# A message-passing layer: the first matrix product on two partition ranges, its second product on 64 rows, and the summed index innermost

### What does this kernel compute?

```python
h = relu(edge_feat @ W1 + b1)                 # 53125 x 32 @ 32 x 64
w = (h @ W2 + b2).reshape(e, 4, 8, 8)         # 64 x 256
s_e, v_e = s[src], v[src]                     # 8 scalars, 8 vectors of 3
m0 = ALPHA * (einsum('ei,eio->eo', s_e * sh0, w_000) + C110 * einsum('eim,em,eio->eo', v_e, sh1, w_110))
m1 = ALPHA * (einsum('ei,em,eio->eom', s_e, sh1, w_011) + einsum('eim,eio->eom', v_e * sh0, w_101))
out0, out1 = segment_sum(m0, dst), segment_sum(m1, dst)   # + self interaction, residual
```

### What was edited?

Two copies of the first weight matrix stand on the diagonal of a 64 x 128 block: three tiles of edges lie in partitions 0 to 31, two in 32 to 63, and one product over 375 columns replaces those over 500 and 125. The relu is one instruction on 128 partitions. The second product runs on 64 rows, of the upper or the lower half in turn, and its bias, which was a 65th row, comes from a second product with three bfloat16 parts of it, computed in the kernel at the start. The columns of the second weight matrix are reordered at the start, so that the sum over i reads neighbours. The products read the gathered scalars directly, with the first harmonic multiplied in after the sum, and the gather waits for the products as well.

```diff
--- before.py
+++ after.py
@@ -30,6 +30,8 @@
 GROUPS = TILES // GROUP
 GEDGES = GROUP * TILE
 WINDOW = 48
+UPPER = 3
+WIDTH = UPPER * TILE
 BODY = 2
 BODIES = GROUPS // BODY
 USES = [(GROUPS + 1) // 2, GROUPS // 2]
@@ -91,9 +93,15 @@
 
 
 
-        w1 = sb("w1", [128, HID0])
-        b1 = sb("b1", [HID0, 1])
+        w1 = sb("w1", [128, 2 * HID0])
+        b1 = sb("b1", [2 * HID0, 1])
+        w2_raw = sb("w2_raw", [128, WCOLS])
+        b2_raw = sb("b2_raw", [1, WCOLS])
         w2 = sb("w2", [128, WCOLS])
+        bias_left = sb("bias_left", [1, WCOLS])
+        bias_parts = sb("bias_parts", [1, PARTS, WCOLS], BF16)
+        bias_rows = sb("bias_rows", [128, WCOLS], BF16)
+        bias_ones = sb("bias_ones", [128, TILE], BF16)
...
@@ -131,11 +139,11 @@
         inv_deg = sb("inv_deg", [ROWS, NODES])
 
         gath = [sb(f"gath{s}", [128, GROUP, FEAT]) for s in range(2)]
-        ef = [sb(f"ef{s}", [128, GEDGES]) for s in range(2)]
-        hid = [sb(f"hid{s}", [128, GEDGES]) for s in range(2)]
+        ef = [sb(f"ef{s}", [128, WIDTH]) for s in range(2)]
+        hid = [sb(f"hid{s}", [128, WIDTH]) for s in range(2)]
         dprod = sb("dprod", [TILE, GROUP, 3, MUL])
-        z_av = [sb(f"z_av{s}", [TILE, GROUP, FEAT]) for s in range(2)]
-        z_sd = [sb(f"z_sd{s}", [TILE, GROUP, 2, MUL]) for s in range(2)]
+        z_v = [sb(f"z_v{s}", [TILE, GROUP, 3 * MUL]) for s in range(2)]
+        z_d = [sb(f"z_d{s}", [TILE, GROUP, MUL]) for s in range(2)]
         distance = [sb(f"distance{s}", [TILE, GROUP, WINDOW]) for s in range(2)]
         prod = sb("prod", [TILE, GROUP, PATHS, MUL, MUL])
         msg = [sb(f"msg{s}", [TILE, GROUP, ROWS]) for s in range(2)]
@@ -159,8 +167,10 @@
         weights_ps = [psum[:TILE, 0:5, :].rearrange("p k n -> p (k n)")[:, s * GROUP * WCOLS:(s + 1) * GROUP * WCOLS]
                       .rearrange("p (t n) -> p t n", t=GROUP) for s in range(2)]
         SHARED = [GROUP - 1, 0]
-        FIRST = (GROUP - 1) * TILE
-        hid_ps = [(0, FIRST, psum[:HID0, 5, 0:FIRST]), (FIRST, GEDGES, psum[:HID0, 6, 0:TILE])]
+        UPPER_FIRST = [GROUP - UPPER, 0]
+        LOWER_FIRST = [0, UPPER]
+        ROW_ORDER = [[2, 0, 3, 1, 4], [1, 3, 2, 4, 0]]
+        hid_ps = [psum[:, 5 + s, 0:WIDTH] for s in range(2)]
         window_ps = psum[0:ROWS, 7, 0:WINDOW]
 
 
...
@@ -317,6 +331,10 @@
                 sp.dma_start(si[MUL * (m + 1):MUL * (m + 2), MUL + m:MUL + m + 3 * MUL - 2:3], si1_in,
                              allow_slow_non_contiguous=True).then_inc(par_in, 16)
             sp.dma_start(columns[:, :], columns_in.broadcast_to([128, COUNTS])).then_inc(par_in, 16)
+            sp.wait_ge(bias_split, 5)
+            for k in range(PARTS):
+                for half in (0, HID0):
+                    sp.dma_start(bias_rows[half + k:half + k + 1, :], bias_parts[:, k, :]).then_inc(bias_in, 16)
             n_pass = passes(sp)
             sp.wait_ge(zeroed, 1)
 
@@ -324,7 +342,11 @@
                 i, n, s, use, _, third = group(0)
                 if third:
                     sp.wait_ge(hid_summed, n - 1)
-                sp.dma_start(ef[s][0:FEAT, :], ef_t_in[:, bass.ds(i * GEDGES, GEDGES)]).then_inc(ef_in[s], 16)
+                sp.dma_start(ef[s][0:FEAT, :], ef_t_in[:, bass.ds(i * GEDGES + UPPER_FIRST[s] * TILE, WIDTH)]
+                             ).then_inc(ef_in[s], 16)
+                sp.dma_start(ef[s][FEAT:2 * FEAT, 0:GEDGES - WIDTH],
+                             ef_t_in[:, bass.ds(i * GEDGES + LOWER_FIRST[s] * TILE, GEDGES - WIDTH)]
+                             ).then_inc(ef_in[s], 16)
 
             def end(group, j):
                 sp.wait_ge(added[0], (j + 1) * GROUPS)
@@ -345,17 +367,17 @@
             gps.memset(eps[:, :], EPS).then_inc(eps_ready, 1)
             gps.memset(si[:, :], 0.0).then_inc(si_zeroed, 1)
...
@@ -369,6 +391,7 @@
                 if third:
                     pool.wait_ge(d_read, n - 1)
                     pool.wait_ge(factors_ready, n - 1)
+                    pool.wait_ge(weights_read, n - 1)
                 pool.wait_ge(table_in[0], 16)
                 pool.nop(nofuse=True)
                 for t in range(GROUP):
@@ -419,9 +442,12 @@
             nc.scalar.activation(eps_root[:, :], eps[:, :], ACT.Sqrt)
 
             act.wait_ge(zeroed, 1)
-            act.dma_start(w1[0:FEAT, :], w1_in).then_inc(par_in, 16)
-            act.dma_start(b1[:, :], b1_in).then_inc(par_in, 16)
-            act.dma_start(w2[0:HID0 + 1, :], w2_in).then_inc(par_in, 16)
+            for half in range(2):
+                act.dma_start(w1[half * FEAT:(half + 1) * FEAT, half * HID0:(half + 1) * HID0], w1_in
+                              ).then_inc(par_in, 16)
+                act.dma_start(b1[half * HID0:(half + 1) * HID0, :], b1_in).then_inc(par_in, 16)
+                act.dma_start(w2_raw[half * HID0:(half + 1) * HID0, :], w2_in[0:HID0, :]).then_inc(par_in, 16)
+            act.dma_start(b2_raw[:, :], w2_in[HID0:HID0 + 1, :]).then_inc(par_in, 16)
...
@@ -448,6 +474,16 @@
             std_and_table(0)
             n_pass = passes(act)
             act.wait_ge(par_in, PAR_IN)
+
+            def inner_first(to, of, pair):
+
+                return nc.scalar.copy(to[:, pair * 128:(pair + 1) * 128].rearrange("p (c o i) -> p c o i", c=2, i=MUL),
+                                      of.rearrange("p (k c i o) -> p k c o i", k=2, c=2, i=MUL)[:, :, pair, :, :])
+
+            for pair in range(2):
+                inner_first(w2, w2_raw[:, :], pair)
+                last = inner_first(bias_left, b2_raw[:, :], pair)
+            last.then_inc(w2_ready, 1)
             act.wait_ge(graph_in, GRAPH_IN)
 
             def copy_src(group):
@@ -463,9 +499,7 @@
                 act.wait_ge(hid_summed, n + 1)
                 if third:
                     act.wait_ge(weights_ready, n - 1)
-                for a, z, ps in hid_ps:
-                    last = nc.scalar.activation(hid[s][0:HID0, a:z], ps, ACT.Relu, bias=b1[:, 0:1])
-                last.then_inc(hid_ready, 1)
+                nc.scalar.activation(hid[s][:, :], hid_ps[s], ACT.Relu, bias=b1[:, 0:1]).then_inc(hid_ready, 1)
 
             def distances(to, i):
 
@@ -497,9 +531,9 @@
                 if third:
                     act.wait_ge(weights_read, n - 1)
                 for t in range(GROUP):
-                    nc.scalar.activation(z_av[s][:, t, :], gath[s][0:TILE, t, :], ACT.Copy,
-                                         scale=sh_all[:, bass.ds(i * GROUP + t, 1), 0])
-                nc.scalar.copy(z_sd[s][:, :, 0, :], gath[s][0:TILE, :, 0:MUL]).then_inc(factors_ready, 1)
+                    last = nc.scalar.activation(z_v[s][:, t, :], gath[s][0:TILE, t, MUL:FEAT], ACT.Copy,
+                                                scale=sh_all[:, bass.ds(i * GROUP + t, 1), 0])
+                last.then_inc(factors_ready, 1)
 
             def ahead(group):
 
@@ -619,17 +653,17 @@
             n_pass = passes(pe)
             pe.wait_ge(par_in, PAR_IN)
             pe.wait_ge(filled, 1)
+            pe.wait_ge(w2_ready, 1)
+            pe.wait_ge(bias_in, 2 * PARTS * 16)
             pe.wait_ge(h_t_ready[0], 1)
             for ph in range(3):
                 def hidden(group):
 
                     i, n, s, use, second, third = group
-                    pe.wait_ge(ef_in[s], (use + 1) * 16)
-                    if second:
-                        pe.wait_ge(hid_ready, n)
-                    for a, z, ps in hid_ps:
-                        last = nc.tensor.matmul(ps, w1[:, :], ef[s][:, a:z], start=True, stop=True)
-                    last.then_inc(hid_summed, 1)
+                    pe.wait_ge(ef_in[s], (use + 1) * 32)
+                    if third:
+                        pe.wait_ge(hid_ready, n - 1)
+                    nc.tensor.matmul(hid_ps[s], w1[:, :], ef[s][:, :], start=True, stop=True).then_inc(hid_summed, 1)
 
                 def weights(group):
 
@@ -638,11 +672,16 @@
                     pe.wait_ge(hid_ready, n + 1)
                     if third:
                         pe.wait_ge(weights_read, n - 1)
-                    for t in sorted(range(GROUP), key=lambda t: t == SHARED[s]):
+                    for t in ROW_ORDER[s]:
                         if t == SHARED[s] and second:
                             pe.wait_ge(weights_read, n)
-                        last = nc.tensor.matmul(weights_ps[s][:, t, :], hid[s][:, t * TILE:(t + 1) * TILE], w2[:, :],
-                                                start=True, stop=True)
+                        upper = UPPER_FIRST[s] <= t < UPPER_FIRST[s] + UPPER
+                        half, at = (0, t - UPPER_FIRST[s]) if upper else (HID0, t - LOWER_FIRST[s])
+                        nc.tensor.matmul(weights_ps[s][:, t, :], bias_ones[half:half + HID0, :],
+                                         bias_rows[half:half + HID0, :], start=True, stop=False)
+                        last = nc.tensor.matmul(weights_ps[s][:, t, :],
```

(59 more changed lines are left out.)

### Where does the old version spend its time?

The page is one execution under the profiler, slowest core; times in us unless marked ns, Lnnn a source line. Parts: engine busy times, 40 slices in busy tenths (PEclk is TensorE's granted clock), DMA queues, the critical chain, the costliest instruction groups (busy, mean ns, idle before and its releaser), DMA issues.

```text
span 1181.4 us, 26910 instructions
## 1 busy us (share of the span) xinstructions
PE 906.6 (77%) x7016; PEld 603.0 (51%) x7016; DVE 953.2 (81%) x1995; ACT 576.1 (49%) x1980; POOL 822.9 (70%) x798
## 2 busy tenths in 40 slices
PE   2768687877877878787868787887877787888885
PEld 1445455545555555555755454454545454555554
DVE  6699999999999999999979666676635976766652
ACT  2455555656556555555424444443541354554442
POOL 4777777777777777777426887888771577777773
PEclk9798989899989899989858988898988799999987
DMA  3111111111111111111011000000000000000000
GB/s 101 24 26 26 24 26 23 26 24 26 26 24 26 24 26 26 23 26 24 11 26 40 12 10 11 11 11 10 11 12 14 11 13 11 12 12 11 12 11 21
DMA packets 31117, 24.93 MB, mean 21 GB/s; under 512 B 14630, under 2 KB 27313, under 8 KB 30996
## 3 DMA queue, kind: packets, MB, share of 16 engines
q0 software_dynamic: 24480, 12.58, 7.1%
q1 hardware_dynamic: 5452, 10.30, 3.2%
q10 hardware_dynamic: 1160, 1.74, 0.5%
HBM read 22.96 MB, written 1.61 MB: 21 GB/s over the span
## 4 chain that ended last, share of the span: by engine, by line
issue 31%; DVE 23%; PE 17%; POOL 11%; DMA 11%; DVEq 6%; ACT 1%; POOLq 0%; ACTq 0%; SPq 0%
POOL pool_rows L406 10%; DMA pool_rows<-table,pool_src 9%; PE psum L721 7%; DVE prod L896 5%; DVE prod L900 5%; DVEq L866 4%; PE psum L745 3%; DVE prod L894 2%; DVE column_hot L1027 2%; PE psum L732 2%; DVE z_sd L884 1%; DVE msg L918 1%; PE psum L777 1%; PE psum L680 1%; DVE acc L871 1%
## 5 line engine op out<-in xcount | busy, mean ns | idle before, releaser
L375 POOL DMA_INDIRECT gath<-table,src_slot x425 | 402.2, 946 | 162.1 <-issue 122.4
L406 POOL DMA_INDIRECT pool_rows<-table,pool_src x340 | 397.0, 1168 | 118.9 <-issue 97.5
L721 PE MATMUL psum<-column_hot,row_hot 125*128 125x432 bf16 x1530 | 315.0, 362 | 17.8 <-DVE column_hot L1027 12.0
L910 DVE TENSOR_REDUCE msg<-prod 125x240 f32<-125x1920 f32 x85 | 307.0, 3612 | 0.1
L1027 DVE TENSOR_SCALAR column_hot<-columns,key 125x1200 bf16<-125x1200 int16 x510 | 267.8, 525 | 0.0
L1025 DVE TENSOR_SCALAR row_hot<-columns,src_p 125x125 bf16<-125x125 int16 x510 | 137.0, 269 | 132.7 <-PE psum L721 131.7
L721 PEld LDWEIGHTS psum<-column_hot,row_hot 125*128 125x128 bf16 x1530 | 152.0, 104 | 147.4 <-issue 34.7
L644 PE MATMUL psum<-w,hid 128*125 128x256 f32 x850 | 222.5, 412 | 0.0
L473 ACT ACTIVATE distance<-const,dst_rel 125x48 f32<-125x48 f32 x765 | 189.3, 328 | 0.3
L467 ACT ACTIVATE hid<-psum,b 64x500 f32<-64x500 f32 (+1 forms) x170 | 78.5, 510 | 223.5 <-PE psum L631 223.5
L656 PE MATMUL psum<-hot,msg 125*96 125x48 f32 x850 | 94.9, 261 | 120.6 <-DVE msg L918 120.4
(11 more groups left out here) (111 smaller groups left out, 581.6 us busy)
## 6 DMA issues: line engine op xcount, KB each, us to landing
gath<-table,src_slot POOLq DMA_INDIRECT x425
ef<-in_ef_t_dram SPq DMA_DIRECT2D x85, 78.1 KB, 1.9
pool_rows<-table,pool_src POOLq DMA_INDIRECT x340, 2.4
table<-h ACTq DMA_DIRECT2D x3, 390.6 KB
inv_deg<-inv_row SPq DMA_DIRECT2D x1, 1171.9 KB, 7.0
sh_all<-in_sh_dram SPq DMA_DIRECT2D x1, 830.1 KB
x<-in_x_dram SPq DMA_DIRECT2D x1, 390.6 KB
out_dram<-h ACTq DMA_DIRECT2D x1, 390.6 KB
```

The costliest lines, as they stand in the source:

```text
L375: pool.indirect_dma_start(out=gath[s][:, t, :], out_offset=None, in_=tables[0], in_offset=bass.IndirectOffsetOnAxis(ap=src_slot[s][:, t:t ...
L406: pool.indirect_dma_start(out=pool_rows[s][:, t, :], out_offset=None, in_=tables[ph], in_offset=bass.IndirectOffsetOnAxis(ap=pool_src[s][: ...
L721: last = nc.tensor.matmul(counts_ps[c][:, i, 0:z - a], row_hot[:, e, :], column_hot[:, e, a:z], start=(t == 0), stop=(t == GROUP - 1))
L910: vec.tensor_reduce(msg[s][:, :, 0:SUMS].rearrange("p t (c o) -> p t c o", c=PATHS), prod[:, :, :, :, :].rearrange("p t c i o -> p t c o i ...
```

### How fast was the old version?

| | |
|---|---|
| time, median of 3 (lowest to highest) | 1180.21 us (1172.38 to 1183.1) |
| profiled execution: its time, its span | 1183.3 us, 1181.4 us |
| mean granted TensorE clock | 0.897 |
| busy, whole span: VectorE, TensorE, GpSimd, ScalarE | 953.2, 906.6, 822.9, 576.1 us |
| 50 to 570 us: VectorE, TensorE, GpSimd, ScalarE | 518.6, 407.6, 381.2, 300.3 us of 520 |
| first gather starts, last gather starts | 30.21 us, 576.62 us |
| last window of the first aggregation is added | 597.11 us |

### What happened to the run time?

New time over old: 1.0307, so slower.

The changed kernel takes 1216.88 us (median of 4 runs, 1207.34 to 1223.48) against 1181.65 us before (median of 4, one run more than in the table of before): a ratio of 1.0307, 95% interval 1.0217 to 1.0397. It is slower.

| us | before | after | difference |
|---|---|---|---|
| first gather starts | 30.21 | 33.21 | +3.0 |
| from there to the end of the last gather | 547.35 | 578.42 | +31.1 |
| from there to the last window's addition | 19.55 | 18.35 | -1.2 |
| from there to the end | 584.3 | 583.5 | -0.8 |

What follows compares the result with a forecast made beforehand. It took a loop of GpSimd's gathers and VectorE's products, 6.7 us per group, to bound the first aggregation: 1180 + 22 + 4 - 3 = 1203 us, stated as 1200 for a possibly quicker release, range 1174 to 1216.

Steps and rivals of the forecast that it cites:

- VectorE's turn: First aggregation, within the loop: VectorE from its start on a group to the products' end, about 5.2 us.
- the release: First aggregation, within the loop: from a slot being freed by the products to the first gather into it, 0.9 us.
- this loop: First aggregation: gathers wait for products reading the slot; 13.4 us for two groups, 6.7 for one, 22 us more in all.
- a release hidden behind other gathers: First aggregation: slot release hides behind the other slot's gathers, GpSimd runs at 6.25 us per group, 1166 us; faster 0.14.
- the contiguous sum: VectorE's sum of 1920 elements in the first aggregation: 2.2 us instead of 3.61, 1.4 us off its turn.
- five gathers: First aggregation, within the loop: GpSimd's five gathers for one group, 5.9 us.
- the time from the last gather's end to VectorE's start on it: First aggregation, within the loop: landing of a group's last gather, 1.35 us.
- The discount: Last step of the sum: some of the release may be quicker behind the new wait, so 1200 us instead of 1203.
- the start: Kernel start: bias parts computed on VectorE between weights and first bases delay the first gather by an estimated 4 us.
- the shorter end: End of the first aggregation: its shorter end returns 3 us.

### Why the prediction had the cause right and the time too low

The forecast was 1200 us, 1174 to 1216; the measured 1216.88 us lies 0.88 us above the range, with two of its four runs inside and two above.

**The cause.** The kernel became slower because its products read the gathered rows themselves, so that the gather into a slot must wait for the products of the group two before. That ties two engines into a loop: gathers, their landing, VectorE's turn, the release. With the scalars copied to a tile of their own by one ScalarE instruction for each group, and the wait gone, everything else of the change kept, the kernel took 1173.15 us in place of 1216.88, 44 us less (beside these later runs the kernel before took 1187 us and not 1182). The wait alone, put into the kernel before, took it from 1187 to 1266 us. The forecast named this loop and the direction. It also gave a chance of 0.14 to a release hidden behind other gathers, at 14 us less than before; the kernel without the wait is 14 us faster than before, but in the changed kernel the release never hid: the next gather began at least 0.81 us behind the products.

**VectorE's gain was real and lost its value.** The forecast put the contiguous sum at 2.2 us; it took 2.15 in place of 3.61, 125 us less over 85 groups. Even without the wait no more than 14 us of the measured time remained of it, a ratio of 0.9879 to the kernel before (0.9806 to 0.9952): GpSimd was the next limit, five gathers of 1.25 us each for a group. The gathers took 532 us there, against 547 before.

**The step that was mis-sized: the loop.** It was put at 13.4 us for two groups, 6.70 for one. Measured were 13.6 and 6.8: 9 us over the stage. The largest term at fault was the time from the last gather's end to VectorE's start on it, 1.35 us by the forecast, 1.56 in the mean of groups 8 to 81 (never under 1.42); 0.21 us in each two groups are 9 us over 85 groups. It had been read from a single row, ScalarE's start on the very last group, behind which no gather follows. Engine and group both misled: behind the last group's gathers of the changed kernel ScalarE started after 1.37 us and VectorE after 1.51, and in the 37 groups from 8 to 81 in which ScalarE waited for gathers it, too, took 1.62 us in the mean. The other terms were good: VectorE's turn 5.25 for 5.2, the release 0.87 for 0.9, five gathers 5.95 for 5.9. As they stand the forecast's terms add up to 13.35 and 20 us; rounding them up to 6.70 and 22 us hid 2 us of the miss. The Trainium skill, "DMA: Bandwidth & Descriptors", section "Anatomy of one DMA — SWDGE (gpsimd) path", puts the fixed part of such a DMA at about 2.0 us, most of it the confirmation that the last byte has landed; here issue to landing had a median of 2.3 us for each gather.

**The discount.** The forecast then took 3 us off, because some of the release might be quicker behind this wait. Nothing in the rows said so, and it was not (0.87 us). Two more terms had no row behind them: the start was put at 4 us and took 3.0; the shorter end was to return 3 and returned 1.2, because TensorE's own products for the self interaction, 7.67 and 4.41 us, lie there, and VectorE's last addition waited 5.60 us for TensorE (5.70 before). Put right, 9 + 3 + 2 - 1 us bring 1200 to 1213. The forecast started from 1180 us and the profiled execution before took 1183.3; with these 3 us it is 1216, beside 1215.3 of the profiled execution after.

**What did not matter.** TensorE's granted clock fell from 0.94 to 0.75 between 60 and 300 us. Without the products for the bias (that part of the result left out) it was 0.54 in the profiled execution, TensorE was busy 206 us of 240 in place of 174, and the time was 1220 us, the same. VectorE waited 2.3 us in 500 for TensorE.

**The sum in the loop.** Much of the loop was one instruction that need not be there. With VectorE's sum ahead of its wait for the next gather, same instructions and same waits, the time was 1184.17 us, equal to before (0.9982, 0.9951 to 1.0013). It was not 1172, because the sum had covered up to 0.22 us for a result just written, and about 0.6 us in each group ahead of an addition whose place comes from a register load. With these VectorE's turn alone takes 6.4 us; it waited for gathers 0.7 us in 500.

### What carries over to other kernels?

When a change lets an engine read a buffer directly instead of a copy, ask first when the buffer now comes free: here an instruction of 0.2 us that was saved on an engine with time to spare held back a transfer on an engine without. With two slots, add up fill, landing, reading and release; if that exceeds twice the time of a fill (here 13.6 us against 12.5) and twice the reading engine's own turn, the slots set the pace, whatever the engines' busy shares say. Take each term from many groups, not from the last one, and from the engine that will wait.

### What did the runs show of the hardware?

With the five products for the bias taken away, TensorE was granted 0.54 of its clock in the profiled execution in place of 0.75 between 60 and 300 us, near the lower of its two levels (1.2 of 2.4 GHz), and its busy time there rose from 174.36 to 206.35 us although 171 fewer instructions ran. Read without the clock, that row looks like a busier engine. That less work lowered the clock is not shown: over whole executions it was 0.75, 0.81, 0.79 and 0.77 in this kernel's four runs, and 0.81, 0.80, 0.82 and 0.79 in the changed kernel's.

A stride of 32 bytes cost the sum of 1920 elements 1.5 us, and the sum of 120 elements nothing that can be seen (0.28 us, as a multiplication of 120). From the end of the VectorE instruction that GpSimd waits for to its next gather 0.87 us passed in the mean, nearly three times the usual gap of 0.30 us between gathers. A register load ahead of a VectorE instruction left VectorE idle for about 0.6 us in a group once no long instruction ran ahead of it (48.1 us in 78 groups).
